# A graph network on eight cores: thirty products of zeros behind the first quad's gather

## What was changed

Thirty products of zeros, 128x128 in bf16, are issued on TensorE in step 1, behind the first unit and ahead of the ranks and the second unit. All products of zeros from step 0 on write the bank PS in place of the bank Z[0].

```diff
-WARM_AT = {-16: 12, -14: 4, -13: 4, -9: 12, -1: 14}
+WARM_AT = {-16: 12, -14: 4, -13: 4, -9: 12, -1: 14, 1: 30}
...
-            def keep_warm(n):
+            def keep_warm(n, bank=Z[0]):
 
                 for _ in range(n):
-                    mm(Z[0][:, 0, :], warm[:, :], warm[:, :], start=True, stop=True)
+                    mm(bank[:, 0, :], warm[:, :], warm[:, :], start=True, stop=True)
...
                 for c in due("pe_index", n): index_step(c)
-                keep_warm(WARM_AT.get(n, 0))
+                keep_warm(WARM_AT.get(n, 0), Z[0] if n < 0 else PS)
```

## What the kernel has to compute

```python
for l in range(2):
    wi, wj = w1[l][:, :d], w1[l][:, d:]
    ai = einsum('bnd,od->bno', h, wi)
    aj = einsum('bnd,od->bno', h, wj)
    m = relu(ai[:, :, None, :] + aj[:, None, :, :] + b1[l])
    m = einsum('bijd,od->bijo', m, w2[l]) + b2[l]
    m = m * adj_mask[..., None]
    h = h + m.sum(axis=2)
out = layernorm(x + h)
```

## Where the time went without the edit

| | |
|---|---|
| time, median of 3 | 114.19 us (113.99 to 115.01) |
| the profiled execution's own time | 114.29 us |
| its span on the slowest core (core 5) | 112.5 us (all cores: 110.3 to 112.5) |
| TensorE busy | 94.8 us, 84% |
| VectorE busy | 80.9 us, 72% |
| GpSimd busy | 68.8 us, 61% |
| ScalarE busy | 50.3 us, 45% |
| chain that ended last | TensorE 45%, VectorE 22%, GpSimd 10%, DMA 9% |
| existing products of zeros | 76, 6.8 us busy |

### One profiled run, no edit

How to read it: one execution, slowest core, us unless ns; L and a number is a source line. 1 busy time by engine, 2 the same in 40 slices (tenths; PEclk the granted TensorE clock), 3 DMA queues, 4 the chain that set the end, 5 groups by cost and what they waited for, 6 DMA issues and landing times.

```text
span 112.5 us, 4093 instructions; the slowest of 8 cores (110.3 to 112.5 us)
## 1 busy us (share of the span) xinstructions
PE 94.8 (84%) x1573; PEld 87.8 (78%) x1573; DVE 80.9 (72%) x293; ACT 50.3 (45%) x121; POOL 68.8 (61%) x90
## 2 busy tenths in 40 slices
PE   6859763998999989989999995998999998996700
PEld 6736553997999989979999994997999997894500
DVE  0146998998879699998389898295668558557850
ACT  4033341262468336625463683372734565627120
POOL 0018982337379758990757929958565658485372
PEclk9999997699999999999999999999999999999955
DMA  2799626100111211101111110112011101110011
GB/s 70 146 261 230 193 58 163 39 6 0 34 25 27 48 34 37 26 0 44 26 42 39 27 30 19 36 42 80 20 39 35 26 19 39 32 50 32 6 55 50
DMA packets 14502, 6.15 MB, mean 55 GB/s; under 512 B 11146, under 2 KB 13838, under 8 KB 14478
## 3 DMA queue, kind: packets, MB, share of 16 engines
q1 hardware_dynamic: 14222, 5.31, 19.7%
q0 software_dynamic: 256, 0.52, 1.4%
HBM read 3.05 MB, written 0.52 MB: 32 GB/s over the span
## 4 chain that ended last, share of the span: by engine, by line
PE 45%; DVE 22%; POOL 10%; DMA 9%; issue 7%; SPq 2%; POOLq 1%; ACT 1%; DVEq 0%; ACTq 0%
PE Z L578 16%; DVE take L925 9%; POOL mlo L814 5%; DMA ustack<-parts 5%; PE Z L583 5%; PE PS L554 5%; PE PU L522 4%; PE PS L540 4%; DVE mrest L954 4%; POOL out_dram L843 4%; DMA CF<-in_tables_f_dram 3%; DVE junk L888 2%; DVE perm L893 2%; PE Z L581 2%; PE PA L505 1%
## 5 line engine op out<-in xcount | busy, mean ns | idle before, releaser
L578 PE MATMUL Z<-parts,take 128*128 128x128 bf16 x528 | 49.4, 220 | 3.1 <-DMA ustack<-parts 2.4
L578 PEld LDWEIGHTS Z<-parts,take 128*128 128x128 bf16 x528 | 38.9, 103 | 4.1 <-issue 3.8
L814 POOL TENSOR_TENSOR mlo<-mrest 128x512 bf16<-128x512 f32 x31 | 32.0, 1039 | 16.0 <-DVE mrest L954 15.4
L695 ACT ACTIVATE m<-Z 128x512 f32<-128x512 f32 (+1 forms) x48 | 26.9, 561 | 31.0 <-PE Z L583 24.0
L583 PE MATMUL Z<-ustack,CB 99*128 99x128 bf16 x165 | 36.4, 220 | 0.0
L954 DVE SCALAR_TENSOR_TENSOR mrest<-Z,m 128x512 f32<-128x512 f32 x32 | 21.9, 683 | 5.6 <-ACT m L695 5.6
L925 DVE TENSOR_TENSOR take<-rank,CB 128x112 bf16<-128x112 bf16 (+9 forms) x88 | 20.9, 300 | 0.0
L808 POOL TENSOR_TENSOR parts<-uvrest,parts 128x256 bf16<-128x256 f32 x16 | 10.8, 673 | 10.1 <-ACT parts L681 10.0
L540 PE MATMUL PS<-W,m 128*128 128x20 f32 (+1 forms) x96 | 16.4, 250 | 0.2
L583 PEld LDWEIGHTS Z<-ustack,CB 99*128 99x128 bf16 x165 | 15.9, 96 | 0.0
L540 PEld LDWEIGHTS PS<-W,m 128*128 128x128 f32 x96 | 14.7, 191 | 0.9 <-issue 0.5
(11 more groups left out here) (94 smaller groups left out, 155.1 us busy)
## 6 DMA issues: line engine op xcount, KB each, us to landing
ustack<-parts SPq DMA_DIRECT2D x90, 24.0 KB, 1.9
CB<-in_tables_bf_dram SPq DMA_DIRECT2D x3, 352.0 KB, 5.3
adj_in<-in_adj_turned_dram SPq DMA_DIRECT2D x2, 128.0 KB, 3.4
x_in<-in_x_dram SPq DMA_DIRECT2D x2, 128.0 KB, 5.2
w1T<-in_w_turned_dram SPq DMA_DIRECT2D x1, 256.0 KB, 4.6
adj_in<-in_adj_turned_dram SPq DMA_DIRECT2D x1, 256.0 KB, 3.7
x_in<-in_x_dram SPq DMA_DIRECT2D x1, 256.0 KB, 4.5
CF<-in_tables_f_dram SPq DMA_DIRECT2D x1, 187.0 KB, 4.3
```

The costliest lines, as they stand in the source:

```text
L578: mm(o, take[:, g, 128 * t:128 * t + 128], parts[:, s, p, D:2 * D], start=(p == 0), stop=False)
L695: nc.scalar.activation(m[:, k % 2, tiles, :], Z[q][:, 0:tiles.stop - tiles.start, :], ACT.Relu).then_inc(m_ok[q], 1)
L814: P.tensor_tensor(mlo[:, k % 2, tiles, :], rest, top(rest), ALU.subtract).then_inc(mlo_ok[q], 1)
```

## A guess before measuring

VectorE was taken to set the stretch before the rank product, and the slowest core the kernel's gain: core 5 from 112.5 to 112.0 us, a kernel gain of 0.3 to 0.8 us, forecast 113.8 us (113.1 to 114.8).

## Timing with the edit

Change in run time: -0.84%.

With the thirty products the kernel takes 113.58 us (median of 20 runs, 113.08 to 114.58); the kernel before took 114.75 us in the same comparison (median of 20 runs). The ratio is 0.9916, with a 95% interval of 0.9890 to 0.9942: a gain of 0.84%, clear of the noise and under 1%. The profiled execution took 113.30 us and its slowest core spans 111.5 us.

The account below looks back on a forecast made before the run.

Parts of the forecast that it names:

- a clock held through the gap: Behind the first quad's products on TensorE: added products shrink the idle time to 0.4 to 0.9 us, leaving the clock at 1.00.
- the products fit: Core 5, before the rank product: thirty products take up to 2.0 us and fill 2.37 us of waiting for VectorE's nz.
- what one core wins in the stretch: Rank product to third projection: 4.81 us on core 5, 4.32 us on core 6 at full clock, a difference of 0.49 us.
- the core without a gap: Core 7: products delay the rank product by up to 2.0 us; if such a core is among the slowest, about 115.4 us.
- the kernel gains what the slowest core gains: Whole kernel: core 5 ends near 112.0 us in place of 112.5, so the kernel gains 0.3 to 0.8 us.
- another core's span of 111.7 us: Core 6, with the same gap already at full clock, was to stay at 111.7 us.
- waits that might take the gain back: Behind the stretch: later waits on VectorE and on GpSimd could take back the gain of 0.3 to 0.8 us.

## Review

### Why the prediction was right, and where it was too small

The forecast was 113.8 us (113.1 to 114.8), a change within 1%. The kernel took 113.58 us, with a ratio of 0.9916 to before (0.9890 to 0.9942). The time and the direction came true, and so did the mechanism that it named, a clock held through the gap; but it named only one of two causes. That the time lies so near is partly luck: the forecast took 0.4 us off 114.19 us, and the change took about 1 us off the 114.75 us that the kernel before needed beside it.

**The main cause: two things, and each by itself gives most of the gain.** The first is the clock. Behind the first unit TensorE stood idle for 2.2 to 2.6 us on seven of eight cores, and on three of them its granted clock then fell to 0.50, the 1.2 GHz level. With the gap filled by eight wide products and the program kept at its old length, all eight cores stay at 1.00, the packets that carry its code stay where they were, and the kernel is 0.7% faster (ratio 0.9930, 0.9893 to 0.9966). The second is the length of TensorE's program. With thirty products of a single column in the gap it is as long as with the change, but the clock still fell on four of eight cores; this kernel is 0.7% faster as well (ratio 0.9931, 0.9897 to 0.9964), with a granted clock over its executions of 0.966 against 0.964. The change has both and gained 0.84%; which of the two gave more of it isn't shown.

The Trainium skill, "TensorE: Matmul & The Clock Gate", section "What's actually happening", has TensorE at 1.2 GHz when idle and at 2.4 GHz when kept busy. The trace agrees on three cores; four others kept 1.00 behind gaps of 2.2 to 2.6 us, and one had no gap, so a single profile shows only a part of what is lost.

**Right: the products fit.** The prediction said that up to 2.0 us of products would fit into 2.37 us of idle time, because VectorE sets the end of the gap. The thirty took 1.7 us and left 0.4 to 0.7 us idle on seven of eight cores.

**Right: what one core wins in the stretch.** From the rank product to the third projection it counted 4.81 us on a core with the clock lost (core 5) and 4.32 us on one with it, and so 0.49 us to win. After the change core 5 takes 4.32 us.

**Right, and harmless: the core without a gap.** It feared a core without idle time in front of the rank product, which the thirty products would hold back. It occurred on one core, which still ended at 111.1 us, under the slowest core's 111.5 us.

**Missed: the size, "the kernel gains what the slowest core gains".** It put 0.4 us on the gain of the slowest core and took another core's span of 111.7 us in one execution as a floor. The whole change gave 0.84% of 114.75 us, that is 0.96 us, and the clock by itself 0.70% of 114.52 us, that is 0.80 us. One profile's second slowest core is no floor: in the twenty executions after the change the slowest core was core 1, 2 or 3 in seventeen and core 0 or 6 in three, so a loss that strikes other cores in each execution can raise the slowest of eight. Whether the clock gives more than the 0.49 us of one core isn't shown, as its interval goes from 0.39 to 1.23 us.

**Missed: thirty products are also thirty places in the program.** The prediction took everything behind the stretch as unchanged, but for waits that might take the gain back. Yet of the 14 packets of the instruction queue (q8), which carry TensorE's code, those near 46, 67 and 88 us come 2 to 3 us earlier. They meet other transfers of `ustack`, the rows that SyncE copies by DMA for TensorE, and TensorE waits for these 0.99 us per core after the change and 1.69 us before it. With thirty one-column products, the clock lost, it waits 0.94 us. Splitting the products that stand at the very start, so that the program is thirty longer with no work added and the gap left idle, also makes the kernel faster, by 0.5% (ratio 0.9947, 0.9908 to 0.9986), with 0.76 us of these waits. Over its executions the granted clock was 0.966 against 0.964, so a better clock doesn't explain that gain; but in its profile four cores had no gap, where one had none before, and part of the gain may come from there. The larger step leaves no doubt that the length matters: with the first products split so that the program is sixty longer, again with the same work, the kernel is 3.35% slower (ratio 1.0335, 1.0275 to 1.0395).

**What stays open.** The two do not add up in the measurement: the clock alone gave 0.7%, the longer program alone 0.5% and 0.7%, both by other means (eight wide products in the gap, 22 of the first products split) 0.6% (0.9909 to 0.9970), and the change 0.84%. The intervals are some 0.3 to 0.4% wide to either side, so whether the shift of the code packets adds to the change's gain or overlaps with it can't be told from these runs. That the shift acts through the `ustack` waits is argued from one profiled execution of each kernel. Whether the bank that the products write matters was not tried.

### What to carry to other kernels

Products of zeros in a gap whose end another engine sets cost nothing here as long as they ended before it, and saved the clock that the gap would lose; look at all cores, as the clock falls only on some of them in one execution. Instructions added to an engine's program also move its later code transfers, here by 0.7 to 4.2 us for thirty products: in a kernel with small urgent DMA transfers compare a change with one of the same instruction count, or a half per cent (here up to three) is credited to the wrong cause. If a change needs filler work, a few wide instructions can do the same as many narrow ones and move the rest of the program less: here eight wide products held the clock on all cores as thirty narrow ones did.

### What the runs showed of the hardware

- A transfer of 24 KB that a packet of code (16 KB) meets landed in 3.4 to 3.9 us in place of 1.9 us on core 5 of the kernel before (3.91 us, from 65.44 us) and on core 3 with sixty products more at the start (3.43 us, from 91.95 us). Over the eight cores of the kernel before the median is 2.6 us for the 214 that meet one and 1.8 us for the 410 that don't. The Trainium skill, "Runtime: NRT & Kernel Launch", section "Instruction fetch mechanics", has blocks of 256 instructions; thirty products with their weight loads are 60 of them, and at one q8 packet every 6 to 8 us that is an estimate of 1.4 to 1.9 us by which they come earlier. Those near 46, 67 and 88 us came 2 to 3 us earlier, all those behind the products 0.7 to 4.2 us.
- After idle times of 1.4 to 1.6 us with thirty products of one column in front, TensorE's clock was 0.50 to 0.55 on four of eight cores; with ten full products and 1.3 to 2.1 us idle it fell on one, behind 2.1 us.
